# Turned scores of a transformer layer's attention: two key blocks side by side in row halves of TensorE

## The chip, the cores and the metric

The kernel runs on one core of a Trainium2 chip. The metric is device time in microseconds (us), from the start of the program to its end, as the median of a few executions. A TensorE matmul is written here as "128x512": the output has 128 rows and 512 columns; "64*128" in a row of the profile says that the stationary operand has 64 rows and 128 columns. A half-height matmul occupies 64 of the 128 rows of the array, and two of them on different halves can run at the same time.

## The reference, cut to what matters

Two layers, each `x = x + attention(norm(x)) * silu(ffn(norm(x)))`. The change touches only the attention of layer 0: batch 4, sequence 1024, 16 query heads of width 64, 4 key/value heads, softmax taken apart in each of 16 chunks of 64 keys:

```python
def _fixed_split_attention(x, w_q, w_k, w_v, w_o):      # x after a dynamic convolution
    q = (x @ w_q.T).reshape(B, S, NH, HD).transpose(0, 2, 1, 3)
    k, v = ...                                           # NKV = 4 heads, repeated 4 times
    kc = k.reshape(B, NH, C, SPLIT, HD)                  # C = 16 chunks of 64 keys
    scores = jnp.einsum('bhqd,bhckd->bhcqk', q, kc) * scale
    w = jax.nn.softmax(scores, axis=-1)                  # inside each chunk
    chunk_out = jnp.einsum('bhcqk,bhckd->bhcqd', w, vc)
    sum_w = w.sum(axis=-1, keepdims=True)
    combined = (chunk_out * sum_w).sum(axis=2)
    total = sum_w.sum(axis=2)
    out = combined / (total + 1e-09)
    return out.transpose(0, 2, 1, 3).reshape(B, S, NH * HD) @ w_o.T
```

Layer 0's feed-forward part picks one expert of 8 for each batch; layer 1 has a causal attention and a mixture of 16 experts. They stand before and after the stretch that the change touches.

## The kernel before, in words

The program is written engine by engine, with explicit semaphores; nothing reorders it. Layer 0's attention runs in 128 **slots**. Slot h works on one query head of one batch and one half (512) of its queries, the keys being all 1024, in 8 **units** of 128 keys. Every engine runs the same loop over h, and several slots are in flight at once. In the loop's own words, in slot h:

- **TensorE** issues `scores` of slot h+2 (four tiles of 128 queries against 1024 keys, each in two half-height matmuls side by side, leading float16 part only, PSUM banks 0 and 1), `turn_maxima` of slot h+1 (the chunk maxima turned over into bank 7), `turned_scores` of slot h (keys on the rows, queries on the columns, one unit after the other into banks 2 and 3 by turns), `sum_chunks` of slot h-1 (sums of exponentials over each chunk, into bank 7), `spread_inverse` of slot h-1 (their inverses back to all keys, bank 5), `quarter` (one unit of `products`, the multiplication with the values, float32, bank 4, both heads of a pair), and every other slot `queries` (even h) or `project_output` (odd h). In 14 slots `project_shared` projects keys, and in 14 values.
- **VectorE** takes `maxima` of each tile of scores straight from banks 0 and 1 (one instruction of 1024 columns), `invert` of the sums, and `normalize` (four instructions of 1024 columns a slot). `scores` of the next tile waits for the maxima of the one before, since there is one pair of banks.
- **ScalarE** computes `exps`, one 128x512 instruction for each unit, and makes the operands: `q_leading` (the float16 leading part of the queries), `max_rows` (maxima as rows of an operand), `leading_inverse`, `output`, `whole_queries` (even h), `copy_shared` for keys and values.
- **GpSimd** adds up units 0 to 6 of the exponentials (`sum_units`, six instructions a slot, each waiting for the one before) and makes lesser parts: `q_rest`, `two_parts`. In slot h it runs sum_units(h, 1), q_rest(h+3), two_parts(h-1), sum_units(h, 2) to (h, 6). `two_parts` waits for ScalarE's `leading_inverse`, and `sum_chunks` of TensorE waits for the last of the sums.

The turned scores need more than float16 accuracy. Each unit is two full-height matmuls that accumulate: key rows 0 to 63 and 64 to 127 hold the leading part and the rest of the keys (`kst`), against the queries' leading part laid down twice (`qhi`); then the leading keys (`kst2`) against the queries' rest (`q2`), whose further 32 rows hold the maxima, matched with 32 rows of chunk numbers in `kst2`. So one unit is leading x leading, rest x leading, leading x rest, and minus the maximum. Unit u waits for the exponentials of unit u-2, since banks 2 and 3 take turns:

```python
if h * U + u >= 2:
    pe.wait_ge(e_ready, h * U + u - 1)
dst = ps[:, 2 + u % 2, :]
```

The names: `ps` is all of PSUM; `big` in a row is the exponentials or whatever shares their buffers; `att_t` the running sums; `negm` the negated maxima; `zinv`, `zinv_hi`, `zinv_two` the inverses and their parts. Lines of the profile: L1571/L1572 scores, L1582 turn_maxima, L1594/L1595 turned_scores, L1610 sum_chunks, L1620 spread_inverse, L1633 products, L1557 queries, L1734 project_output on TensorE; L741 exps, L733 max_rows, L722/L723 q_leading, L712/L713 whole_queries, L772 leading_inverse, L779 output, L753 to L756 copy_shared of keys on ScalarE; L1099 maxima, L1107 invert, L1113 normalize, L1091 keys_rest on VectorE; L489 sum_units, L471 q_rest, L479 two_parts on GpSimd. A float32 matmul shows as two records.

## Time and profile before

| | us |
|---|---|
| median of three runs (lowest to highest) | 2498.78 (2492.98 to 2500.79) |
| profiled execution, its own time | 2495.93 |
| its span, first to last instruction | 2494.2 |
| TensorE busy | 2373.2 (95% of the span) |
| VectorE busy | 2085.4 (84%) |
| ScalarE busy | 1635.7 (66%) |
| GpSimd busy | 1588.6 (64%) |
| first and last turning of maxima (slot markers, 128 of them) | 102.4 and 1536.7 |

The span is 2494.2 us, and the profiled execution took 2495.93 us, so 1.7 us lie outside the span. The last two figures bound the stretch in which layer 0's attention slots run: one `turn_maxima` for each slot. Shares of busy time are averages over all stages; within the slots TensorE's records follow each other almost without a hole, and what follows is read from single slots.

### The profile page before, as it was taken

How to read it: one execution, taken by the hardware profiler on the slowest of the kernel's cores; microseconds unless marked ns; L12 is line 12 of the kernel's file. 1: busy time of each engine (PE TensorE's matmuls, PEld its weight loads, DVE VectorE, ACT ScalarE, POOL GpSimd, SP SyncE). 2: the span in 40 equal slices, each digit the busy share in tenths (PEclk: the TensorE clock that was granted, in tenths of full speed). 3: DMA queues.
4: the chain of work that ended last, by engine and by line, in shares of the span. 5: the costliest groups of instructions: out<-in, count | busy, mean ns of one | idle time of the engine just before them, and what ended most of it. 6: DMA issues, size and time to landing. Idle time of an engine off the chain costs nothing.

```text
span 2494.2 us, 47898 instructions
## 1 busy us (share of the span) xinstructions
PE 2373.2 (95%) x17448; PEld 1051.3 (42%) x17448; DVE 2085.4 (84%) x2418; ACT 1635.7 (66%) x3041; POOL 1588.6 (64%) x1321
## 2 busy tenths in 40 slices
PE   6889999999999999999999999799999999999997
PEld 3333333333333333333333333566677534343443
DVE  5499999899999999999999998788789866767674
ACT  5577677776667767677766676687888744444442
POOL 1178888778888778887778888421000176766665
PEclk9999999999999999999999999899999999999999
DMA  4000000000000000000000000200000000000000
GB/s 107 0 1 1 1 1 1 1 1 1 1 1 1 1 1 1 1 1 1 1 1 1 1 1 1 69 2 10 2 2 2 2 1 4 8 1 10 1 10 9
DMA packets 29357, 16.55 MB, mean 7 GB/s; under 512 B 8648, under 2 KB 28232, under 8 KB 29128
## 3 DMA queue, kind: packets, MB, share of 16 engines
q1 hardware_dynamic: 29128, 13.49, 2.1%
q8 instruction: 144, 2.36, 0.4%
q14 instruction: 85, 0.70, 0.1%
HBM read 11.39 MB, written 2.10 MB: 5 GB/s over the span
## 4 chain that ended last, share of the span: by engine, by line
PE 76%; DVE 15%; issue 4%; ACT 4%; DMA 0%; POOL 0%; SPq 0%; POOLq 0%; ACTq 0%; DVEq 0%
PE ps L1633 15%; PE ps L1594 8%; PE ps L1595 7%; PE ps L1571 5%; DVE negm L1099 5%; PE ps L1987 5%; PE ps L1846 4%; DVE big L1113 4%; PE ps L1610 2%; PE ps L1696 2%; PE ps L1807 2%; PE ps L1698 2%; PE ps L1697 2%; PE ps L1557 2%; PE ps L1780 2%
## 5 line engine op out<-in xcount | busy, mean ns | idle before, releaser
L489 POOL TENSOR_TENSOR att_t<-att_t,big 128x512 f32<-128x512 f32 x640 | 823.7, 1287 | 80.2 <-ACT big L741 7.8
L741 ACT ACTIVATE big<-ps 128x512 f32<-128x512 f32 x1024 | 575.9, 595 | 319.2 <-PE ps L1595 314.2
L1099 DVE TENSOR_REDUCE negm<-ps 128x16 f32<-128x1024 f32 x512 | 616.9, 1205 | 73.2 <-PE ps L1572 72.6
L1113 DVE TENSOR_TENSOR big<-big,ps 128x1024 f32<-128x1024 f32 x512 | 608.6, 1210 | 3.4 <-PE ps L1620 3.0
L1633 PE MATMUL ps<-big 128*64 128x512 f32 x2048 | 525.7, 614 | 0.0
L1594 PE MATMUL ps<-qhi,kst 128*128 128x512 f16 x1024 | 394.0, 385 | 9.9 <-ACT big L741 9.0
L1595 PE MATMUL ps<-q,kst 128*128 128x512 f16 x1024 | 389.7, 381 | 0.0
L489 POOL TENSOR_TENSOR att_t<-big 128x512 f32<-128x512 f32 x128 | 161.9, 1265 | 187.6 <-PE ps L1610 133.3
L1331 DVE TENSOR_REDUCE neg<-ps 128x2 bf16<-128x1024 f32 (+1 forms) x192 | 181.9, 947 | 78.8 <-PE ps L1812 39.1
L1571 PE MATMUL ps<-kst,qhi 64*128 64x512 f16 x512 | 198.7, 388 | 26.2 <-DVE negm L1099 25.4
L969 ACT ACTIVATE vbd<-ps 128x1024 f32<-128x1024 f32 (+3 forms) x128 | 107.2, 838 | 163.0 <-PE ps L1854 102.6
L1594 PEld LDWEIGHTS ps<-qhi,kst 128*128 128x128 f16 x1024 | 99.6, 97 | 249.7 <-issue 153.5
L1696 PE MATMUL ps<-vbd,big 128*128 128x128 f16 x1024 | 182.3, 222 | 21.8 <-DVE big L1286 21.7
L600 POOL TENSOR_TENSOR att_t<-att_t,vbd 128x1024 f32<-128x1024 f32 (+1 forms) x96 | 173.9, 1812 | 35.2 <-ACT vbd L969 30.2
L733 ACT ACTIVATE q<-ps 32x128 f16<-32x128 f32 x512 | 137.0, 268 | 90.3 <-PE ps L1582 85.8
L1633 PEld LDWEIGHTS ps<-big 128*64 128x64 f32 x2048 | 113.8, 136 | 189.2 <-issue 163.2
L471 POOL TENSOR_TENSOR q<-big,qhi 64x512 f16<-64x512 f32 x128 | 147.3, 1151 | 68.9 <-ACT qhi L723 68.9
L1698 PE MATMUL ps<-vbd,big 128*128 128x128 f16 x1024 | 182.2, 222 | 0.0
L1697 PE MATMUL ps<-big 128*128 128x128 f16 x1024 | 182.2, 222 | 0.0
L1305 DVE SCALAR_TENSOR_TENSOR big<-ps,att_t,big 128x128 f32<-128x128 f32 x508 | 142.6, 343 | 41.4 <-PE ps L1698 41.3
L822 ACT ACTIVATE big<-ps,b_sb 128x512 f32<-128x512 f32 x256 | 161.9, 683 | 15.6 <-DVE big L1286 14.1
L1286 DVE TENSOR_TENSOR big<-big 128x1024 f16<-128x1024 f32 x128 | 160.2, 1252 | 13.8 <-ACT big L829 13.0
(238 smaller groups left out, 4345.9 us busy)
## 6 DMA issues: line engine op xcount, KB each, us to landing
x_sb<-in_L_attn_hidden_states SPq DMA_DIRECT2D x4, 512.0 KB, 4.8
big<-in_L_ffn_W SPq DMA_DIRECT2D x8, 256.0 KB, 2.8
big<-in_L_ffn_w SPq DMA_DIRECT2D x4, 512.0 KB, 5.4
big<-in_L_ffn_w SPq DMA_DIRECT2D x8, 256.0 KB, 6.2
out_x<-x_sb SPq DMA_DIRECT2D x4, 512.0 KB, 3.2
big<-in_L_attn_Wqkv SPq DMA_DIRECT2D x1, 768.0 KB, 7.9
big<-in_L_attn_w_q SPq DMA_DIRECT2D x1, 512.0 KB, 5.5
big<-in_L_attn_w_o SPq DMA_DIRECT2D x1, 512.0 KB, 6.6
```

The source lines that it names most:

```text
L489: last = nc.gpsimd.tensor_tensor(w, e[:, 0] if u == 1 else w, e[:, u], ALU.add)
L741: nc.scalar.activation(weights_of(h)[:, u, :], ps[:, 2 + u % 2, :], ACT.Exp).then_inc(e_ready, 1)
L1099: nc.vector.tensor_reduce(negm[h % 2][:, t, 0:16], s_ps.rearrange("p (u c r) -> p c u r", u=U, c=NCH), mybir.AxisListType.XY, ALU.max, neg ...
L1113: nc.vector.tensor_tensor(e, e, ps[:, 5, :].unsqueeze(1).to_broadcast([P, 2, BANK]), ALU.mult).then_inc(p_ready, 1)
L1331: nc.vector.tensor_reduce(neg1[t // HALF + part][:, t % HALF, :], tiles, AX, ALU.max, negate=True).then_inc(s1_max, 1)
L1571: nc.tensor.matmul(ps[:, 0, :], qhi[i][near(g), tile], kst[near(g), g, 0:BANK], start=True, stop=True)
L1594: nc.tensor.matmul(dst, kst[:, g, u * P:(u + 1) * P], qhi[i][:, cols], start=True, stop=False)
L1595: nc.tensor.matmul(dst, kst2[:, g, u * P:(u + 1) * P], q2[i][:, cols], start=False, stop=True).then_inc(st_psum, 1)
L1633: last = nc.tensor.matmul(ps[m * D:(m + 1) * D, 4, :], V[:, g, u, :], weights_of(2 * k + m)[:, u, :], start=(u == 0), stop=(u == U - 1))
L1696: nc.tensor.matmul(dst, hi, w_hi, start=(f == 0), stop=False)
L1697: nc.tensor.matmul(dst, hi, w_lo, start=False, stop=False)
L1698: last = nc.tensor.matmul(dst, lo, w_hi, start=False, stop=(f == F1 // P - 1))
```

## The change

Turned scores are computed for two units (2v and 2v+1) at once: one on rows 0 to 63 of TensorE, the other on rows 64 to 127, into bank 2 and bank 3. For this `kst` (leading keys), `kst2` (rest of the keys), `qhi` (leading queries) and `q2` (rest of the queries) are each kept whole on both halves of the partitions, and the maxima get an operand of their own on both halves (`maxima_rows`, in the place of a buffer that far keys used), matched with one block of chunk numbers (`chunk_of_key`). A pair of units is four times two half-height matmuls; a pair waits for the exponentials of both units of the pair before (`e_ready`, h * U + 2 * v). ScalarE makes `q_leading` in one 128x512 instruction instead of two of 64x512, `whole_queries` in four instead of two, `max_rows` in eight instead of four, and the keys in four copies for each call (before: four or six); VectorE's `keys_rest` has four instructions instead of two. The maxima are turned by two 64-column float32 matmuls instead of one transpose. The orders of TensorE, ScalarE and VectorE within a slot change too. The diff, cut to its core:

```diff
                     pool.wait_ge(st_psum, (h - 3) * U)
-                nc.gpsimd.tensor_tensor(q2[i][0:D, cols], q_whole[0:D, h % 2], qhi[i][0:D, cols],
+                nc.gpsimd.tensor_tensor(q2[i][:, cols], q_whole[:, h % 2], qhi[i][:, cols],
                                         ALU.subtract).then_inc(q_ready, 1)
 
             def two_parts(h):
...
                     act.wait_ge(q_hi, 2 * k)
-                nc.scalar.mul(q_whole[0:D, 0], ps[0:D, 7, :], SCALE)
-                nc.scalar.mul(q_whole[0:D, 1], ps[D:P, 7, :], SCALE).then_inc(q_copied, 1)
+                for m in range(2):
+                    for rows in rows_of:
+                        last = nc.scalar.mul(q_whole[rows, m], ps[rows_of[m], 7, :], SCALE)
+                last.then_inc(q_copied, 1)
 
             def q_leading(h):
 
...
                     act.wait_ge(st_psum, (h - 3) * U)
-                nc.scalar.copy(qhi[i][0:D, cols], q_whole[0:D, h % 2])
-                nc.scalar.copy(qhi[i][D:P, cols], q_whole[0:D, h % 2]).then_inc(q_hi, 1)
+                nc.scalar.copy(qhi[i][:, cols], q_whole[:, h % 2]).then_inc(q_hi, 1)
 
             def max_rows(h):
 
-                i, cols = q_place(h)
                 act.wait_ge(mt_psum, h + 1)
-                if h >= 4:
-                    act.wait_ge(st_psum, (h - 3) * U)
+                if h >= 2:
+                    act.wait_ge(st_psum, (h - 1) * U)
                 for t in range(HALF):
-                    c0 = cols.start + t * P
-                    last = nc.scalar.mul(q2[i][MROWS, c0:c0 + P], turned[32 * t:32 * t + 32, :], 0.5)
+                    for rows in rows_of:
+                        last = nc.scalar.mul(maxima_rows[rows.start:rows.start + 32, h % 2, t * P:(t + 1) * P],
+                                             turned[32 * t:32 * t + 32, :], 0.5)
                 last.then_inc(mt_ready, 1)
 
...
                         whole = ps[near(kv), 7, :]
-                        nc.scalar.copy(kst[near(kv), kv, cols], whole)
-                        if i:
-                            nc.scalar.copy(far_keys(kv), whole)
-                        last = nc.scalar.copy(kst2[0:D, kv, cols], whole)
+                        for rows in rows_of:
+                            last = nc.scalar.copy(kst[rows, kv, cols], whole)
                     last.then_inc(k_hi, 1)
                 else:
                     act.wait_ge(v_psum, shared_count(what, b, g, i))
...
                     exps(h, 1)
+                if 0 <= h + 3 < SLOTS:
+                    q_leading(h + 3)
+                if here:
                     exps(h, 2)
+                    exps(h, 3)
+                if h % 2 == 0 and pair_left(h) is not None:
+                    output(pair_left(h))
                 if 0 <= h - 1 < SLOTS:
                     leading_inverse(h - 1)
-                if here:
-                    exps(h, 3)
                 if shared_of(h) is not None:
                     copy_shared(h)
                 if here:
                     exps(h, 4)
-                if h % 2 == 0 and pair_left(h) is not None:
-                    output(pair_left(h))
                 if here:
                     exps(h, 5)
...
                 for kv in (g, g + 1):
-                    last = nc.vector.tensor_tensor(kst[far(kv), kv, cols], ps[near(kv), 7, :], kst[near(kv), kv, cols], ALU.subtract)
+                    for rows in rows_of:
+                        last = nc.vector.tensor_tensor(kst2[rows, kv, cols], ps[near(kv), 7, :], kst[near(kv), kv, cols], ALU.subtract)
                 last.then_inc(k_ready, 1)
 
...
                     normalize(h - 1, 0)
-                    normalize(h - 1, 1)
                 if shared_of(h) is not None:
                     keys_rest(h)
+                if late:
+                    normalize(h - 1, 1)
                 fill(h, 2)
                 fill(h, 3)
                 if h % 2 and pair_left(h) is not None and pair_left(h) % (NH // 2) == NH // 2 - 1:
...
                 tile = slice(cols.start + t * P, cols.start + (t + 1) * P)
-                nc.tensor.matmul(ps[:, 0, :], qhi[i][near(g), tile], kst[near(g), g, 0:BANK], start=True, stop=True)
-                nc.tensor.matmul(ps[:, 1, :], qhi[i][far(g), tile], far_keys(g), start=True, stop=True).then_inc(s_psum, 1)
+                for m in range(2):
+                    last = nc.tensor.matmul(ps[:, m, :], qhi[i][rows_of[m], tile], kst[rows_of[m], g, m * BANK:(m + 1) * BANK], start=True,
+                                            stop=True)
+                last.then_inc(s_psum, 1)
 
             def turn_maxima(h):
 
...
                 bank_free(h - 1)
-                nc.tensor.transpose(turned, negm[h % 2][:].rearrange("p a b -> p (a b)"), ident[:]).then_inc(mt_psum, 1)
-
-            def turned_scores(h, u):
+                for m in range(2):
+                    last = nc.tensor.matmul(ps[rows_of[m], 7, 0:P], negm[h % 2][:, 2 * m:2 * m + 2, :].rearrange("p a b -> p (a b)"), ident[:],
+                                            start=True, stop=True)
+                last.then_inc(mt_psum, 1)
+
+            def turned_scores(h, v):
 
                 g = head_of(h)[2]
                 i, cols = q_place(h)
-                if u == 0:
+                if v == 0:
                     pe.wait_ge(mt_ready, h + 1)
                     pe.wait_ge(q_ready, h + 1)
-                if h * U + u >= 2:
-                    pe.wait_ge(e_ready, h * U + u - 1)
-                dst = ps[:, 2 + u % 2, :]
-                nc.tensor.matmul(dst, kst[:, g, u * P:(u + 1) * P], qhi[i][:, cols], start=True, stop=False)
-                nc.tensor.matmul(dst, kst2[:, g, u * P:(u + 1) * P], q2[i][:, cols], start=False,
-                                 stop=True).then_inc(st_psum, 1)
+                if h or v:
+                    pe.wait_ge(e_ready, h * U + 2 * v)
+                for x, y in ((kst, qhi), (kst, q2), (kst2, qhi)):
+                    for m in range(2):
+                        u = 2 * v + m
+                        nc.tensor.matmul(ps[:, 2 + m, :], x[rows_of[m], g, u * P:(u + 1) * P], y[i][rows_of[m], cols],
+                                         start=(x is kst and y is qhi), stop=False)
+                for m in range(2):
+                    nc.tensor.matmul(ps[:, 2 + m, :], chunk_of_key[rows_of[m], :], maxima_rows[rows_of[m], h % 2, :], start=False,
+                                     stop=True).then_inc(st_psum, 1)
 
             def sum_chunks(h):
 
...
                 if here:
-                    turned_scores(h, 2)
-                    turned_scores(h, 3)
+                    turned_scores(h, 1)
+                quarter(h, 2)
                 if shared_of(h) is not None:
                     project_shared(h)
-                quarter(h, 2)
                 if h == SLOTS:
                     turn_x(1, 1)
                 if more:
                     scores(h + 2, 3)
                 if here:
-                    turned_scores(h, 4)
...
```

What stands in a row now, at three places of an ordinary stretch. First TensorE, from the turning of the maxima to the turned scores that follow the second tile of scores, before (L1594/L1595 turned scores, L1571/L1572 scores, L1633 products, L1610 chunk sums):

```order
L1582 MATMUL ps<-ident,negm 128x128
L1594 MATMUL ps<-qhi,kst 128x512
L1595 MATMUL ps<-q,kst 128x512
L1571 MATMUL ps<-kst,qhi 128x512
L1572 MATMUL ps<-big,qhi 128x512
L1633 MATMUL ps<-big 64x512 x2
L1610 MATMUL ps<-att_t,chunk_rows 32x128 x4
L1610 MATMUL ps<-big,chunk_rows 32x128 x4
L1571 MATMUL ps<-kst,qhi 128x512
L1572 MATMUL ps<-big,qhi 128x512
L1594 MATMUL ps<-qhi,kst 128x512
```

The same place in the changed kernel (L1581 turned maxima, L1638 products, L1597/L1600 turned scores of two units, L1568 scores, L1615 chunk sums):

```order
L1581 MATMUL ps<-ident,negm 64x128 x2
L1638 MATMUL ps<-big 64x512 x2
L1597 MATMUL ps<-qhi,kst 128x512 x2
L1597 MATMUL ps<-q,kst 128x512 x2
L1597 MATMUL ps<-qhi,kst 128x512 x2
L1600 MATMUL ps<-wk_dup,row_chunks 128x512 x2
L1568 MATMUL ps<-kst,qhi 128x512 x2
L1638 MATMUL ps<-big 64x512 x2
L1615 MATMUL ps<-att_t,chunk_rows 32x128 x4
L1615 MATMUL ps<-big,chunk_rows 32x128 x4
L1568 MATMUL ps<-kst,qhi 128x512 x2
L1597 MATMUL ps<-qhi,kst 128x512 x2
```

The turning of the maxima has moved ahead of the first products, the first two units stand together before the scores, and the third and fourth come as one group.

Then TensorE in the later part of an even slot, before: spread_inverse (L1620), queries (L1557), two units, scores, products.

```order
L1620 MATMUL ps<-zinv_two,row_chunks 128x128 x4
L1557 MATMUL ps<-hcur_odd,wt 128x512
L1594 MATMUL ps<-qhi,kst 128x512
L1595 MATMUL ps<-q,kst 128x512
L1594 MATMUL ps<-qhi,kst 128x512
L1595 MATMUL ps<-q,kst 128x512
L1571 MATMUL ps<-kst,qhi 128x512
L1572 MATMUL ps<-big,qhi 128x512
L1633 MATMUL ps<-big 64x512 x4
```

And in the changed kernel: a pair of units, queries (L1553), spread_inverse (L1625), scores, a pair of units, products.

```order
L1597 MATMUL ps<-qhi,kst 128x512 x2
L1597 MATMUL ps<-q,kst 128x512 x2
L1597 MATMUL ps<-qhi,kst 128x512 x2
L1600 MATMUL ps<-wk_dup,row_chunks 128x512 x2
L1553 MATMUL ps<-hcur_odd,wt 128x512
L1625 MATMUL ps<-zinv_two,row_chunks 128x128 x4
L1568 MATMUL ps<-kst,qhi 128x512 x2
L1597 MATMUL ps<-qhi,kst 128x512 x2
L1597 MATMUL ps<-q,kst 128x512 x2
L1597 MATMUL ps<-qhi,kst 128x512 x2
L1600 MATMUL ps<-wk_dup,row_chunks 128x512 x2
L1638 MATMUL ps<-big 64x512 x2
```

The queries have moved ahead of spread_inverse, and the scores ahead of the last pair of units.

ScalarE in an even slot, before: three exponentials, leading_inverse (L772), two exponentials, output (L779), one exponential, whole_queries (L712, L713), two exponentials, q_leading (L722, L723) and max_rows (L733) for later slots.

```order
L741 ACTIVATE big<-ps 128x512 x3
L772 ACTIVATE zinv_hi<-zinv,lower 128x128
L741 ACTIVATE big<-ps 128x512 x2
L779 ACTIVATE big<-ps 128x512
L741 ACTIVATE big<-ps 128x512
L712 ACTIVATE big<-ps 64x512
L713 ACTIVATE big<-ps 64x512
L741 ACTIVATE big<-ps 128x512 x2
L722 CAST qhi<-big 64x512
L723 CAST qhi<-big 64x512
L733 ACTIVATE q<-ps 32x128 x4
```

And in the changed kernel (L736 exps, L718 q_leading, L772 output, L765 leading_inverse, L708 whole_queries, L727 max_rows):

```order
L736 ACTIVATE big<-ps 128x512 x2
L718 CAST qhi<-big 128x512
L736 ACTIVATE big<-ps 128x512 x2
L772 ACTIVATE big<-ps 128x512
L765 ACTIVATE zinv_hi<-zinv,lower 128x128
L736 ACTIVATE big<-ps 128x512 x2
L708 ACTIVATE big<-ps 64x512 x4
L736 ACTIVATE big<-ps 128x512 x2
L727 ACTIVATE wk_dup<-ps 32x128 x8
```

leading_inverse now stands behind the fourth exponential and behind output, and the copies of queries and maxima have doubled in number.

## Rows read from the trace of the kernel before

**Rows 1.** The page, span and busy time of each engine.

```profile
span 2494.2 us, 47898 instructions
...
PE 2373.2 (95%) x17448; PEld 1051.3 (42%) x17448; DVE 2085.4 (84%) x2418; ACT 1635.7 (66%) x3041; POOL 1588.6 (64%) x1321
```

**Rows 2.** The chain of waits, 602 to 614 us: start us, us, what.

```profile
602.45 0.11 PE ps L1582
602.55 0.22 PE ps L1594
...
602.99 0.32 PE ps L1571
```

**Rows 3.** Timeline of TensorE, turned maxima two slots apart: start, length, engine, line.

```profile
602.28 0.27 PE L1582 MATMUL ps<-ident,negm 128*128 128x128 f32 x1
...
623.85 0.27 PE L1582 MATMUL ps<-ident,negm 128*128 128x128 f32 x1
```

**Rows 4.** All of L1582, turned maxima: ns min/median/max, first and last start.

```profile
L1582 PE MATMUL ps<-ident,negm x128: 271/273/300, 102.4 to 1536.7; 128*128 128x128 f32 x128
```

**Rows 5.** Timeline of TensorE in one slot: chunk sums, scores, products.

```profile
604.25 0.43 PE L1610 MATMUL ps<-att_t,chunk_rows 128*32 128x128 f32 x8
...
604.49 0.40 PE L1610 MATMUL ps<-big,chunk_rows 128*32 128x128 f32 x8
...
604.83 0.39 PE L1571 MATMUL ps<-kst,qhi 64*128 64x512 f16 x1
...
606.11 1.08 PE L1633 MATMUL ps<-big 128*64 128x512 f32 x4
```

**Rows 6.** Timeline of TensorE, layer 1's turned scores in row halves.

```profile
2010.11 0.39 PE L1846 MATMUL ps<-qhi,kst 64*128 64x512 f16 x2
2010.33 0.38 PE L1846 MATMUL ps<-q,kst 64*128 64x512 f16 x2
```

**Rows 7.** Timeline of ScalarE, slots 602 to 622 us.

```profile
602.59 1.11 ACT L733 ACTIVATE q<-ps 32x128 f16<-32x128 f32 x4 [0.27 <-PE ps L1582]
...
606.28 0.39 ACT L772 ACTIVATE zinv_hi<-zinv,lower 128x128 f16<-128x128 f32 x1
...
619.38 0.59 ACT L779 ACTIVATE big<-ps 128x512 f32<-128x512 f32 x1
...
619.86 0.60 ACT L741 ACTIVATE big<-ps 128x512 f32<-128x512 f32 x1
...
620.46 0.59 ACT L712 ACTIVATE big<-ps 64x512 f32<-64x512 f32 x1
...
621.06 0.59 ACT L713 ACTIVATE big<-ps 64x512 f32<-64x512 f32 x1
```

**Rows 8.** Timeline of GpSimd in one slot: two_parts, sum_units.

```profile
607.29 0.42 POOL L479 TENSOR_TENSOR zinv_two<-zinv,zinv_hi 128x128 f16<-128x128 f32 x1
...
607.67 6.93 POOL L489 TENSOR_TENSOR att_t<-att_t,big 128x512 f32<-128x512 f32 x5
```

**Rows 9.** Timeline: a turned score handed to ScalarE.

```profile
605.37 0.38 PE L1595 MATMUL ps<-q,kst 128*128 128x512 f16 x1
...
605.79 0.60 ACT L741 ACTIVATE big<-ps 128x512 f32<-128x512 f32 x1 [0.98 <-PE ps L1595]
```

**Rows 10.** Timeline: exponentials handed to TensorE, which waits.

```profile
155.95 1.08 ACT L741 ACTIVATE big<-ps 128x512 f32<-128x512 f32 x2
156.59 0.10 PEld L1594 LDWEIGHTS ps<-qhi,kst 128*128 128x128 f16 x1 [1.79 <-ACT big L741]
```

**Rows 11.** Timeline: spread_inverse handed to VectorE, which waits.

```profile
142.74 0.39 PE L1620 MATMUL ps<-zinv_two,row_chunks 128*128 128x128 f16 x4
...
143.16 2.35 DVE L1113 TENSOR_TENSOR big<-big,ps 128x1024 f32<-128x1024 f32 x2 [0.22 <-PE ps L1620]
```

**Rows 12.** Instructions by line: copies and rests of shared keys.

```profile
L1091 DVE TENSOR_TENSOR kst<-ps,kst 64x512 f16<-64x512 f32 x32 | 22.0, 689 | 15.4 <-ACT kst L756 14.7
...
L753 ACT CAST kst<-ps 64x512 f16<-64x512 f32 x32 | 18.6, 580 | 4.9 <-PE ps L1541 3.0
```

37 lines of the change are left out of this document (15 added, 22 removed).

## The prediction

> **What bounds the kernel now.** I read the page first, then the chain of waits inside an ordinary slot, then the timeline of each engine in the same slot. The page shows TensorE busy for 95% of the span and every other engine well below [rows 1]; that is a mean over stages, so the slot decides. There the chain of waits stays on TensorE from one turning of the maxima to the next. It also shows what a change of matmul shape costs: a full-height matmul that follows its like takes 0.22 us, a half-height one that follows a full-height one takes 0.32 [rows 2]. So each change of shape costs 0.10 us. Two slots take 21.57 us, from 602.28 to 623.85 [rows 3], that is 10.79 each. All 128 turnings lie between 102.4 and 1536.7 us [rows 4], 11.29 apart on average: some slots carry extra work (keys, values, the next batch's convolution and norm).
>
> **TensorE's own work.** The stream of turned scores is as long after as before. A unit was two matmuls of 0.22 us; a pair of units is four times two half-height matmuls, and layer 1 already runs this form at 0.22 from one two to the next (2010.11 to 2010.33) [rows 6]. So a slot has 16 x 0.22 before and 4 x 4 x 0.22 after. What falls is the number of shape changes. Before, a slot has 11 of them; after, scores and turned scores have one shape, and the turned maxima have the shape of the products beside them: 9. That takes away 2 x 0.10 = 0.20 us. The turning itself was 0.11 us [rows 2] and is now a float32 matmul in two column halves. Its nearest row is the first half of the chunk sums, which has the same number of columns and precision: 604.25 to 604.49, 0.24 us [rows 5]. Its bounds are 0.11 and 0.24; I take 0.24, plus 0.13. TensorE alone would need 10.79 - 0.20 + 0.13 = 10.72 us a slot, 21.44 for two.
>
> **What the new order makes wait.** GpSimd's five dependent sums take 6.93 us, and two_parts 0.38 before them (607.29 to 607.67) [rows 8]. two_parts waits for ScalarE's leading_inverse, which waits for the chunk sums of the slot before, which wait for GpSimd's last sum: a ring once round each slot. Before, leading_inverse stood behind the third exponential only. From the start of the chunk sums the ring was: 0.58 to the scores (604.25 to 604.83) [rows 5], 0.22 scores, 0.10 shape, 0.43 one unit, 0.17 the rest of the last matmul (0.39 less 0.22) and 0.04 to ScalarE (605.37 + 0.38 to 605.79) [rows 9], 0.49 exponential (605.79 to 606.28), 0.39 leading_inverse [rows 7, 9], 0.09 to GpSimd, 0.38, 6.93, 0.09 back to TensorE: 9.91 us, 0.88 of slack under 10.79. (ScalarE to a waiting TensorE took 0.04: 155.95 + 0.60 to 156.59 [rows 10]; for GpSimd no row of mine shows it, and I take 0.09 each way; at 0.04 the ring is 0.10 shorter.)
>
> After, leading_inverse stands behind the fourth exponential, which comes with a whole pair, and in even slots behind output too, which waits for a product of the values. The even slot: 0.58, 0.22, the pair 0.87, 0.10 shape, 1.08 product to its end [rows 5], 0.04, output 0.48 (619.38 to 619.86), leading_inverse 0.39 [rows 7], 0.09, 0.38, 6.93, 0.09. Sum 11.25 us. The odd slot has no output: 0.58, 0.22, 0.87, 0.21 to ScalarE, two exponentials 0.98, 0.39, 0.09, 0.38, 6.93, 0.09. Sum 10.74, level with TensorE's 10.72. Two slots: 21.99 instead of 21.57, plus 0.42.
>
> **Over the kernel.** 64 such pairs. In about 8 of them (means, centring and variance of the next norm, convolution) VectorE already stretches the slot and hides the wait, so 56 x 0.42 = 23.5 us. Slots with values or keys are odd, and leave the even slot's 11.25 as it is. The keys: VectorE's rests grow from two to four instructions of 0.69 in each of 16 calls, at most 16 x 1.38 = 22 us; ScalarE's copies fall from six to four of 0.58 in 8 calls, at most 8 x 1.16 = 9 us less [rows 12]. Either end assumes that nothing covers it; I take the middle, plus 6. GpSimd's q_rest has twice the rows in as many columns and falls into the time in which it now waits; q_leading loses one instruction of ScalarE, which had idle time there: nothing. The cleared buffers at the start lie beside loads: nothing. Sum plus 29.5: 2495.9, the profiled execution's own time, becomes 2525.4. That execution lies 2.9 below the median of the runs; on the median's scale I forecast 2528 us.
>
> **Rivals.** (a) *Everything is covered; faster.* If leading_inverse comes in time after all, TensorE's 21.44 is the length of two slots: 0.13 x 64 = 8 us less, and up to 9 for the keys, so 2482 to 2491 on the median's scale; with a turning as cheap as 0.11 another 17 less. For it: no other engine is over 84% busy [rows 1], and the chain of before is TensorE alone. Against it: the ring lost all its slack of 0.88 by rows that are measured one by one. It decides if the ring is at least 0.5 shorter in even slots than I add up.
>
> (b) *The two cancel; no change.* The ring does not bind, but in even slots the queries now stand ahead of spread_inverse. From there TensorE needs 0.22 + 0.10 + 0.22 + 0.87 + 0.10 = 1.51 us to the products that want the first normalised units. VectorE needs 0.42 to start (142.74 to 143.16), about 1.18 for one of the two instructions in 2.35 [rows 11], and 0.09 back: 1.69. A wait of 0.18 in every other slot makes 21.62 for two: 64 x 0.05 = 3 us more, 2502. For it: it needs no ring, only this order. Against it: the same as against (a).
>
> (c) *ScalarE decides; slower still.* A pair now fills both banks, so the next pair waits for both exponentials. From the second pair of an even slot to that of the odd one, ScalarE's way is 0.87 + 0.21, 1.08 for two exponentials [rows 10], 0.04, 0.87 + 0.21, 0.98, four copies of queries at 0.60 (620.46 to 621.06), 0.98, eight of maxima at 0.28 (1.11 for four) [rows 7], 1.08, 0.04: 11.00 us, and with TensorE's 10.72 for the other slot 21.72. That is 0.27 under the ring of GpSimd. It decides when its handovers and copies are together more than 0.27 longer; with six handovers 0.12 longer each it is 22.4 for two slots, 56 x 0.83 = 46 plus the keys' 6: 2551. The Trainium skill, "TensorEngine Tiling (Array Packing)", Performance Considerations, warns of this way: tiling speeds up TensorE but not the reading of PSUM, whose copies may become the bottleneck, and its Gotcha 1 says that row tiles write to different banks. No row of before shows such a wait in layer 0, since its banks take turns there; by that rule the sum would be (c)'s, without it the ring's.
>
> **How the numbers follow.** Forecast (the ring of GpSimd binds even slots) 0.55, (a) 0.18, (b) 0.17, (c) 0.10. What a measurement of this kernel can tell from no change is 0.3%, about 7.5 us: 2491 to 2506. Faster: (a) and little else, 0.20. Same: (b), 0.17. Slower: the forecast and (c), 0.63. The likeliest case's own range is 2512 to 2541: the ring with handovers of 0.04 and the keys at minus 9, up to the keys at plus 22. Since cases of both signs hold much, the range reaches from 2486, half of (a), to 2550, most of (c).
>
> **What would show it.** Right: two slots about 22.0 us apart, even ones near 11.25 between the starts of the chunk sums that open and close them; TensorE's weight loads of the chunk sums after even slots waiting for GpSimd, and GpSimd's two_parts idle until leading_inverse, about 1 us in even slots and 0.3 in odd ones; shape changes still 0.10. Wrong in the size: the turned scores in halves at another pace than 0.22, or the turning of the maxima far from 0.24. Wrong in kind: chunk sums that never wait for GpSimd and a chain that stays on TensorE at 10.7 a slot, which is (a); products waiting for VectorE in even slots alone, which is (b); turned scores waiting for exponentials in most slots, which is (c).

## The result, and the profile after

The changed kernel took 2546.86 us (median of four runs, 2545.04 to 2548.16) against 2497.26 us for the kernel before (four runs, 2492.98 to 2500.79): ratio 1.0203, 95% interval 1.019 to 1.0215. It is slower by 49.6 us; the forecast was 2528 us, so the side and the range held and the point was 19 us low.

The page of the changed kernel; span, busy time, then the chain that ended last, and groups of instructions (busy us, mean ns | idle time before them and what ended it):

```profile
span 2545.0 us, 53289 instructions
...
PE 2390.8 (94%) x19880; PEld 1055.7 (41%) x19880; DVE 2109.2 (83%) x2448; ACT 1757.9 (69%) x3537; POOL 1590.6 (63%) x1320
...
PE 68%; DVE 13%; POOL 7%; issue 6%; ACT 5%; DMA 1%; SPq 0%; POOLq 0%; ACTq 0%; DVEq 0%
...
L1107 DVE TENSOR_TENSOR big<-big,ps 128x1024 f32<-128x1024 f32 x512 | 610.4, 1212 | 36.0 <-PE ps L1625 35.5
L1638 PE MATMUL ps<-big 128*64 128x512 f32 x2048 | 547.6, 612 | 13.3 <-DVE big L1107 13.3
```

Against [rows 1] TensorE is 17.6 us busier and the span 50.8 us longer. GpSimd has appeared in the chain. The products (L1638) now wait 13.3 us for VectorE's normalised units, and the normalisations (L1107) wait 35.5 us for TensorE's spread_inverse (L1625). The changed kernel's other lines are L1581 turn_maxima, L1597 and L1600 turned_scores, L1615 sum_chunks, L1553 queries; L736 exps, L765 leading_inverse, L708 whole_queries on ScalarE; L473 two_parts, L483 sum_units on GpSimd.

All turned maxima of the changed kernel, whose first and last start answer to [rows 4]:

```profile
L1581 PEld LDWEIGHTS ps<-ident,negm x512: 132/136/137, 105.5 to 1587.6; 128*64 128x64 f32 x171
```

From the first turning to the last it was 1434.3 us (102.42 to 1536.72) and is 1482.1 (105.47 to 1587.59): 47.8 us more, and 3.0 more ahead of the first. What follows the last is as long as before (957.5 and 957.4 us). So the whole difference lies in layer 0's slots and ahead of them. The 3.0 us ahead are not shown to be the change's: over the edited versions of the changed kernel the first turning came at 104.3 to 107.2 us, and at 106.7 in run 9, which is the kernel before with idle work that starts only behind it. Taken pair by pair the 47.8 split into four parts. An ordinary pair of slots went from 21.57 to 21.98 us; that 0.41, in each of 63 pairs, is 25.8 us. The 14 pairs in which keys are made lost 13.4 us more. The 16 pairs with the next batch's means and convolution lost 6.4 more: three of them went from 22.4 to 24.07 (1.7 each), nine of 22.24 to 23.90 us got 0.9 to 1.3 longer, and four of 23.14 got 0.2 to 0.5 shorter. The remaining 2.2 us lie at the two ends of the stretch.

The timeline of one even slot of the changed kernel, with its neighbours (start, length, engine, line, and in brackets idle time and its releaser):

```profile
1529.52 6.94 POOL L483 TENSOR_TENSOR att_t<-att_t,big 128x512 f32<-128x512 f32 x5
...
1535.39 1.08 PE L1638 MATMUL ps<-big 128*64 128x512 f32 x4
1536.51 0.43 PE L1615 MATMUL ps<-att_t,chunk_rows 128*32 128x128 f32 x8
...
1543.88 0.39 PE L1581 MATMUL ps<-ident,negm 128*64 128x128 f32 x4
...
1546.24 1.08 PE L1638 MATMUL ps<-big 128*64 128x512 f32 x4
1547.25 0.42 PE L1615 MATMUL ps<-att_t,chunk_rows 128*32 128x128 f32 x8
...
1551.10 0.43 POOL L473 TENSOR_TENSOR zinv_two<-zinv,zinv_hi 128x128 f16<-128x128 f32 x1 [0.92 <-ACT zinv_hi L765]
1551.24 1.12 PE L1553 MATMUL ps<-hcur_odd,wt 128*128 128x512 f32 x2
...
1552.20 0.39 PE L1625 MATMUL ps<-zinv_two,row_chunks 128*128 128x128 f16 x4
1552.40 2.40 ACT L708 ACTIVATE big<-ps 64x512 f32<-64x512 f32 x4
...
1552.62 2.35 DVE L1107 TENSOR_TENSOR big<-big,ps 128x1024 f32<-128x1024 f32 x2 [0.37 <-PE ps L1625]
...
1553.39 0.38 PE L1600 MATMUL ps<-wk_dup,row_chunks 64*128 64x512 f16 x2
1553.99 1.08 PE L1638 MATMUL ps<-big 128*64 128x512 f32 x4 [0.22 <-DVE big L1107]
...
1554.95 0.44 PE L1581 MATMUL ps<-ident,negm 128*64 128x128 f32 x4
...
1558.48 0.42 PE L1615 MATMUL ps<-att_t,chunk_rows 128*32 128x128 f32 x8
```

Three things are to be seen. The chunk sums stand 11.23 us apart (1547.25 to 1558.48), the length forecast for the ring of an even slot (11.25), and two_parts sat idle for ScalarE 0.92 us. Those that close an even slot come 0.05 after GpSimd's last sum (1529.52 + 6.94 to 1536.51) and 1.12 after the product before them; the others come 1.01 after it (1546.24 to 1547.25). So the ring makes TensorE wait 0.11. The products began at 1553.99, 0.60 after the last turned score; with the pace of 0.22 and the shape change of 0.10 they could have begun 0.32 after it (in the odd slot 1542.66 to 1542.97), so they waited 0.28. And the turned maxima came 0.96 after the products' start, where the odd slot has 0.91 (1542.97 to 1543.88); in other even slots it is up to 1.07 (600.38 to 601.45). The last is the tail of a wait that no bracket names here; a run below does.

So after this profile I had two causes of nearly one length for the ordinary pair, the ring that was forecast and the products' wait of rival (b), and what would be left without either is not to be read from this trace. Hence experiments that take one away at a time. Whole times are compared with care: the stage after layer 0, which no edit touches, took between 953 and 962 us over these runs, so the sum of the slots (first to last turning, 1482.1 after) is the sharper measure. In every run the measured ratio is to the kernel before of the same chip.

### The profile page after: what moved, and what is told of

It reads as the page before. It is cut to its first block, busy times and chain, and to the rows that moved or that the text cites. A ratio compares the mean times of both kernels' runs of the same rounds, so it can differ in the third digit from the quotient of the medians.

```text
span 2545.0 us, 53289 instructions
## 1 busy us (share of the span) xinstructions
PE 2390.8 (94%) x19880; PEld 1055.7 (41%) x19880; DVE 2109.2 (83%) x2448; ACT 1757.9 (69%) x3537; POOL 1590.6 (63%) x1320
## 4 chain that ended last, share of the span: by engine, by line
PE 68%; DVE 13%; POOL 7%; issue 6%; ACT 5%; DMA 1%; SPq 0%; POOLq 0%; ACTq 0%; DVEq 0%
PE ps L1638 12%; PE ps L1597 8%; POOL att_t L483 6%; PE ps L1987 4%; PE ps L1568 4%; PE ps L1851 4%; DVE big L1107 4%; PE ps L1600 3%; DVE negm L1093 2%; PE ps L1701 2%; PE ps L1553 2%; PE ps L1615 2%; PE ps L1703 2%; PE ps L1702 2%; PE ps L1812 2%
## 5 line engine op out<-in xcount | busy, mean ns | idle before, releaser
L483 POOL TENSOR_TENSOR att_t<-att_t,big 128x512 f32<-128x512 f32 x640 | 825.2, 1289 | 83.0 <-ACT big L736 9.6
L736 ACT ACTIVATE big<-ps 128x512 f32<-128x512 f32 x1024 | 555.9, 595 | 299.8 <-PE ps L1600 294.9
L1107 DVE TENSOR_TENSOR big<-big,ps 128x1024 f32<-128x1024 f32 x512 | 610.4, 1212 | 36.0 <-PE ps L1625 35.5
L1638 PE MATMUL ps<-big 128*64 128x512 f32 x2048 | 547.6, 612 | 13.3 <-DVE big L1107 13.3
L1597 PE MATMUL ps<-qhi,kst 64*128 64x512 f16 x2048 | 392.4, 380 | 17.5 <-ACT big L736 17.2
L727 ACT ACTIVATE wk_dup<-ps 32x128 f16<-32x128 f32 x1024 | 274.0, 268 | 25.4 <-PE ps L1581 14.5
L483 POOL TENSOR_TENSOR att_t<-big 128x512 f32<-128x512 f32 x128 | 162.3, 1268 | 137.2 <-ACT big L736 99.8
L1568 PE MATMUL ps<-kst,qhi 64*128 64x512 f16 x1024 | 199.3, 386 | 31.2 <-DVE negm L1093 30.9
L962 ACT ACTIVATE vbd<-ps 128x1024 f32<-128x1024 f32 (+3 forms) x128 | 107.2, 838 | 160.3 <-PE ps L1859 100.8
L1701 PE MATMUL ps<-vbd,big 128*128 128x128 f16 x1024 | 181.6, 221 | 22.4 <-DVE big L1282 22.3
L1597 PE MATMUL ps<-q,kst 64*128 64x512 f16 x1024 | 195.3, 378 | 0.0
L1600 PE MATMUL ps<-wk_dup,row_chunks 64*128 64x512 f16 x1024 | 195.3, 378 | 0.0
L465 POOL TENSOR_TENSOR q<-big,qhi 128x512 f16<-128x512 f32 x128 | 148.5, 1160 | 74.3 <-ACT qhi L718 74.3
L1638 PEld LDWEIGHTS ps<-big 128*64 128x64 f32 x2048 | 113.1, 136 | 175.0 <-issue 143.4
L1597 PEld LDWEIGHTS ps<-qhi,kst 64*128 64x128 f16 x2048 | 99.8, 94 | 202.0 <-issue 104.0
```

The source lines that it names most:

```text
L483: last = nc.gpsimd.tensor_tensor(w, e[:, 0] if u == 1 else w, e[:, u], ALU.add)
L727: last = nc.scalar.mul(maxima_rows[rows.start:rows.start + 32, h % 2, t * P:(t + 1) * P], turned[32 * t:32 * t + 32, :], 0.5)
L736: nc.scalar.activation(weights_of(h)[:, u, :], ps[:, 2 + u % 2, :], ACT.Exp).then_inc(e_ready, 1)
L1107: nc.vector.tensor_tensor(e, e, ps[:, 5, :].unsqueeze(1).to_broadcast([P, 2, BANK]), ALU.mult).then_inc(p_ready, 1)
L1568: last = nc.tensor.matmul(ps[:, m, :], qhi[i][rows_of[m], tile], kst[rows_of[m], g, m * BANK:(m + 1) * BANK], start=True, stop=True)
L1597: nc.tensor.matmul(ps[:, 2 + m, :], x[rows_of[m], g, u * P:(u + 1) * P], y[i][rows_of[m], cols], start=(x is kst and y is qhi), stop=False)
```

## The experiments

**1. leading_inverse first.** ScalarE's leading_inverse stands ahead of output again.

```diff
-                if h % 2 == 0 and pair_left(h) is not None:
-                    output(pair_left(h))
                 if 0 <= h - 1 < SLOTS:
                     leading_inverse(h - 1)
+                if h % 2 == 0 and pair_left(h) is not None:
+                    output(pair_left(h))
```

> The changed kernel with one swap in ScalarE's even slots: leading_inverse ahead of output. Theory 1 (the ring through GpSimd's sums alone sets the even slots, next comes TensorE with the products' wait for VectorE): the even ring falls from 11.2 to 10.7 us, two ordinary slots from 21.97 to 21.6, 64 pairs: about 21 us less, 2526. Theory 2 (ring and ScalarE's way from queries and maxima to the next pair are nearly level): the pair stops at about 21.8, some 10 us less, 2536, and turned scores of the odd slots now wait for the exponentials. Theory 3 (the ring does not matter): 2547, two slots 21.97.

Measured: 2536.00 us (four runs), ratio 1.0163 (1.0146 to 1.018); sum of the slots 1469.8, which is 12.3 less. But the ordinary pair went only from 21.98 to 21.87. The gain lies elsewhere: twelve pairs with means or convolution got 0.5 to 0.7 shorter each (24.07 to 23.54, 24.44 to 23.90), 6.5 us together, and one pair at the start 1.6. In each of the twelve it is one instruction of VectorE that got shorter. The tiny scaling behind a mean, in the changed kernel and in this run, beside GpSimd's sums:

```profile
552.43 2.68 POOL L483 TENSOR_TENSOR att_t<-att_t,big 128x512 f32<-128x512 f32 x2
...
554.23 0.91 DVE L1010 TENSOR_SCALAR stat<-stat 128x8 f32<-128x8 f32 x1
```

```profile
548.56 2.69 POOL L483 TENSOR_TENSOR att_t<-att_t,big 128x512 f32<-128x512 f32 x2
...
550.90 0.37 DVE L1010 TENSOR_SCALAR stat<-stat 128x8 f32<-128x8 f32 x1
```

It ends 0.02 to 0.03 us after a sum of GpSimd in both (the sums end at 555.11 and 551.25). The centring went from 1.78 to 1.25 us, the convolution's step from 1.80 to 1.28, the variance's scaling from 0.90 to 0.36. The swap let GpSimd's sums start 0.55 us sooner against the slot, so VectorE's work between two buffers of SBUF met another place in them, and the scores behind it waited less for their maxima. That is not the ring. In ordinary slots the ring is level with something else: the two turnings around the products' wait stand 11.07 us apart with the swap as without, the other two 10.80 instead of 10.91.

**2. One of GpSimd's sums less.** The last of the five dependent sums is left out (the sum of the exponentials lacks one unit), 1.4 us off the ring.

```diff
-                last.then_inc(sum_step if u < SUMMED - 1 else sum_ready, 1)
+                last.then_inc(sum_step if u < SUMMED - 2 else sum_ready, 1)
...
-                    sum_units(h, 6)
```

> The changed kernel; GpSimd's last sum of each slot (unit 6) is left out, so its exponentials are missing in the chunk totals. The ring is 1.4 us shorter in every slot, nothing else is. Theory 1 (ring alone): two ordinary slots 21.6, about 21 us less than the changed kernel. Theory 2: 21.75, about 14 us less, with turned scores waiting for exponentials. Theory 3 (ring does not matter): no change.

Measured: 2540.72 us, ratio 1.0184 (1.0164 to 1.0205); sum of the slots 1476.9, 5.2 less; ordinary pair 21.86, the same as in run 1, although 1.4 us went out of the ring. Taking the ring away returns 0.1 of the 0.41. The twelve pairs of run 1 returned nothing (24.07 to 24.05, 23.51 to 23.50), and the scaling in them kept its 0.90 us. So the ring does not decide in the slots with VectorE's extra work either.

**3. Half of the maxima's copies.** Four of ScalarE's eight max_rows copies are left out, so one half of the operand's rows holds no maxima.

```diff
-                    for rows in rows_of:
+                    for rows in rows_of[:1]:
```

> The changed kernel; of max_rows' eight copies four are left out (those for rows 64 to 127; odd units get no maxima). ScalarE has 1.1 us less work in every slot, right before the exponentials. Theories 1 and 2 (the ring binds first): no change, 2547, two ordinary slots 21.97. Rival c of the prediction (ScalarE decides): at least 0.5 us less for two slots, 30 us or more less.

Measured: 2540.87 us, ratio 1.0185 (1.0165 to 1.0205); ordinary pair 21.98, unchanged. 7.0 us less over the slots, 4.8 of it in the first four, where the pipeline fills, and 2.1 in three pairs with the centring (24.79 to 24.08), where the chunk sums of the changed kernel wait 0.77 us for these copies (0.79 before the change). The Trainium skill, "TensorEngine Tiling (Array Packing)", Performance Considerations, warns that the reading of PSUM may become the bottleneck once tiling has packed TensorE. For the evictions of the maxima no ordinary slot of this run bears that out, but run 8 does in the old order; for the copies of the queries runs 5 and 7 do.

**4. Both 1 and 3.**

> Both: leading_inverse ahead of output, and four of max_rows' eight copies left out (odd units get no maxima). Theory 1 (after the ring only TensorE and VectorE's normalising): the same as the swap alone. Theory 2 (ScalarE's way is next): another 0.15 us less for two slots than the swap alone, 21.65, some 10 us below it, about 2526.

Measured: 2531.21 us, ratio 1.0146 (1.0126 to 1.0167); ordinary pair 21.86. The slots' sum is 1464.5, 17.6 less than after; 12.3 and 7.0 make 19.3, so the two add up but for 1.7, and again nearly all of it outside the ordinary slots.

**5. spread_inverse ahead of the queries.** TensorE's order of before at this one place.

```diff
-                if pair_asked(h) is not None:
-                    queries(h)
                 if late:
                     spread_inverse(h - 1)
+                if pair_asked(h) is not None:
+                    queries(h)
```

> The changed kernel with one edit: in TensorE's order the spreading of the inverses (spread_inverse) stands ahead of the pair's queries again, in even slots, as it stood before the change. Theory A (two bars level: the ring through GpSimd's sums, 11.23 us from the chunk sums of an even slot to those of the odd one, and the wait of the products for VectorE's normalised unit, 0.28 us and a tail): the edit takes away the products' wait of 0.28 us but makes spread_inverse itself wait for VectorE's inverses, which stand behind the output and leading_inverse of ScalarE; two ordinary slots 22.2 to 22.5 us in place of 21.98, the whole near 2570 us. Rival B (the products' wait alone costs the time, the ring has slack): the wait goes and nothing takes its place, two ordinary slots 21.6 to 21.7 us, the whole near 2530 us.

Measured: 2563.8 us, ratio 1.0275 (1.0237 to 1.0313), 17 us slower than after; ordinary pair 22.39 (22.50 in five of them). The products' wait is gone, and rival B, that nothing takes its place, is out. The timeline of one even slot of this run shows what did:

```profile
1544.61 0.43 POOL L473 TENSOR_TENSOR zinv_two<-zinv,zinv_hi 128x128 f16<-128x128 f32 x1 [0.93 <-ACT zinv_hi L765]
1545.09 0.40 PE L1625 MATMUL ps<-zinv_two,row_chunks 128*128 128x128 f16 x4 [0.27 <-POOL zinv_two L473]
1545.33 1.08 PE L1553 MATMUL ps<-hcur_odd,wt 128*128 128x512 f32 x2
...
1546.45 2.40 ACT L708 ACTIVATE big<-ps 64x512 f32<-64x512 f32 x4 [0.51 <-PE ps L1553]
...
1548.99 0.44 PE L1581 MATMUL ps<-ident,negm 128*64 128x128 f32 x4 [0.39 <-ACT big L708]
```

spread_inverse waits for two_parts, as expected. The last row was not expected by either theory: the turned maxima wait for ScalarE's four copies of the queries. Queries and turned maxima share bank 7 of PSUM (turn_maxima calls bank_free, which waits for the copies).

**6. Half of the added rests.** Two of keys_rest's four subtractions are left out, and their place is cleared once at the start.

```diff
-                    for rows in rows_of:
+                    for rows in rows_of[:1]:
```

> The changed kernel with two of the four subtractions of each keys_rest left out (the rest of the keys stays zero in the upper half of the rows, so that part of the scores is computed from zeros). It measures what the doubled rest of the keys costs in the slots that make keys. Theory A (the slots with extra work are bound by the engines beside TensorE): the intervals of the slots that make keys get 0.7 to 1.4 us shorter for each of the 16 calls that is not covered, 5 to 20 us in all, the whole 2527 to 2542 us. Rival (the doubled rests lie beside other work): the whole within 3 us of 2547, the intervals unchanged.

Measured: 2534.35 us, ratio 1.0157 (1.0127 to 1.0186); sum of the slots 1467.1, 15.0 less than after. Of these, 13.3 lie in the 14 pairs that make keys: 4.0 in the second pair of all, where the pipeline fills, and most of the others 0.8 each (24.82 to 24.01; one from 25.01 to 23.92). Another 1.2 lie in four pairs without keys, where a pause of GpSimd (last section) went away. The change doubled 32 subtractions to 64 of 0.69 us each, 22 us of VectorE [rows 12]; 13 of the 22 are paid.

**7. Both 1 and 5.**

> The changed kernel with two edits: leading_inverse stands ahead of the output on ScalarE, and spread_inverse ahead of the queries on TensorE. Rival B, in its form that the only thing left after the earlier run with leading_inverse first was the products' wait: two ordinary slots 21.5 us, 0.35 us less than that run's 21.87, the whole near 2515 us. Theory A: the inverses come 0.6 us sooner than without the first edit but are still asked for before the queries have covered them, so spread_inverse waits; two ordinary slots 21.9 to 22.1 us, the whole 2540 to 2550 us.

Measured: 2544.6 us, ratio 1.0198 (1.0168 to 1.0228); ordinary pair 22.12. Rival B is out for good. TensorE now waits for nothing in an even slot but this:

```profile
1508.49 0.38 PE L1625 MATMUL ps<-zinv_two,row_chunks 128*128 128x128 f16 x4
...
1508.76 1.10 PE L1553 MATMUL ps<-hcur_odd,wt 128*128 128x512 f32 x2
...
1509.89 2.40 ACT L708 ACTIVATE big<-ps 64x512 f32<-64x512 f32 x4 [0.24 <-PE ps L1553]
...
1510.97 1.08 PE L1638 MATMUL ps<-big 128*64 128x512 f32 x4
...
1512.44 0.44 PE L1581 MATMUL ps<-ident,negm 128*64 128x128 f32 x4 [0.39 <-ACT big L708]
```

Undisturbed, the turned maxima would start 0.91 after the products, at 1511.88; they start at 1512.44, 0.56 later, 0.15 after the copies end (1512.29). From the queries to the turned maxima it is 3.68 us here and 3.66 in run 5. That is a third wait. Theory A's numbers held (21.9 to 22.1 us for the pair, 2540 to 2550 for the whole), but not its reason: the spreading of the inverses did not wait here at all.

**8. Pairs in the old order.** Turned scores in row halves, but the order of TensorE, ScalarE and VectorE as in the kernel before; a few of the moved steps:

```diff
+                if 0 <= h + 3 < SLOTS:
+                    q_leading(h + 3)
                 if 0 <= h + 1 < SLOTS:
                     max_rows(h + 1)
...
+                if here:
+                    exps(h, 3)
                 if shared_of(h) is not None:
```

> The turned scores in pairs by row halves, with keys and queries on both halves, but with the order of TensorE, ScalarE and VectorE as it was before the change: what the rest of the change (the moved steps) is worth. Theory A, by laying the durations of the rows end to end in that order: about 11.7 us a slot, 23.4 us for two ordinary slots, the whole near 2640 us, because a pair of turned scores needs both banks at once and waits for both evictions of the maxima. Rival (the order is of no weight, the pairs alone set the time): two ordinary slots 21.9 to 22.1 us, the whole 2540 to 2555 us.

Measured: 2763.08 us, ratio 1.1073 (1.1041 to 1.1106). The order has weight, so the rival is out; but the expected 2640 was 123 us low. An ordinary pair took 26.18 us. What the sum of durations had missed stands in the timeline:

```profile
1417.21 0.44 PE L1580 MATMUL ps<-ident,negm 128*64 128x128 f32 x4
...
1417.70 2.23 ACT L727 ACTIVATE wk_dup<-ps 32x128 f16<-32x128 f32 x8 [1.09 <-PE ps L1580]
...
1420.07 0.43 PE L1614 MATMUL ps<-att_t,chunk_rows 128*32 128x128 f32 x8 [1.09 <-ACT wk_dup L727]
```

The chunk sums wait 1.09 us in each slot for the eight copies of the maxima, which lie in bank 7 too, and the pairs wait for exponentials (0.28 to 0.42 each). From the third pair of slots on TensorE idles 123 us at the chunk sums and 53 us for exponentials. So ScalarE decides here, as in rival (c), but mostly at a place that (c) did not name, the chunk sums' bank. The moved steps of the change are what keeps the kernel out of it: they are worth 216 us.

**9 and 10. The same idle work on VectorE, before and after.** One scaling of 128x384 values a slot that nobody reads.

```diff
                     normalize(h - 2, 2)
+                if here_v(h):
+                    nc.vector.tensor_scalar(idle_dst[:], idle_src[:], 2.0, 1.0, ALU.mult, ALU.add)
```

> The kernel before with one idle instruction of VectorE more in each of layer 0's 128 slots (a scaling of 128x384 float32 values that nobody reads), standing behind the normalisation of the third unit. It measures how much more work VectorE takes in the kernel before until the slot gets longer. The instruction is expected to take 0.25 to 0.45 us, 32 to 58 us in all. Theory A (before, VectorE has slack in the ordinary slots, after it has hardly any in the even ones): here the kernel pays less than a third of that, up to 15 us over before. Rival (VectorE sets the pace in both): it pays all of it, 32 to 58 us over before.

> The changed kernel with the same idle instruction of VectorE more in each of layer 0's slots. Theory A: in the even slots it stands ahead of what TensorE waits for, or close to it, so the kernel pays half of it and more: 15 to 50 us over the changed kernel, 2562 to 2597 us, and at least 10 us more than the kernel before pays for the same. Rival (VectorE has as much room as before, and the slots with more work of VectorE got longer for another reason): it pays the same as the kernel before within 5 us.

Measured: the kernel before with it 2520.13 us, ratio 1.0096 (1.0067 to 1.0125); the changed kernel with it 2587.8, ratio 1.0367 (1.0337 to 1.0397). The instructions by line, ns min/median/max, of the one and of the other:

```profile
L1248 DVE TENSOR_SCALAR idle_dst<-idle_src x128: 345/894/1440, 117.7 to 1574.7; 128x384 f32<-128x384 f32 x128
```

```profile
L1243 DVE TENSOR_SCALAR idle_dst<-idle_src x128: 343/380/1470, 117.5 to 1640.7; 128x384 f32<-128x384 f32 x128
```

The instruction has no fixed length (last section), so its busy time has to be read off: 105.3 us before, 87.5 after. The slots' sum grew by 24.8 us before, 24% of it, and by 40.8 after, 47%. So after the change less is left beside TensorE for the same work. That bears out that less is left, but not cleanly. The expected 0.25 to 0.45 us an instruction was too low, and the kernel before paid 23.5 us for it, where theory A had at most 15. And the scaling also got in the way of GpSimd's sums (6.94 us for the five, 7.13 to 7.16 in 43 slots of run 10), which are the ring.

**11 and 12. Half of the inversion.** VectorE inverts half of the columns (0.55 us instead of 0.96); the other half of the inverses is zero. Run 12 has run 1's edit too.

```diff
-                nc.vector.reciprocal(zinv[:], z_ps).then_inc(zinv_ready, 1)
+                nc.vector.reciprocal(zinv[:, 0:64], z_ps[:, 0:64]).then_inc(zinv_ready, 1)
```

> The changed kernel with VectorE inverting only half of the sums' columns in layer 0 (the other half of the inverses stays zero, so half of the weights are left unnormalised at zero): 0.4 to 0.5 us of VectorE less in each slot, ahead of the normalised unit for which the products wait in even slots. It takes away the products' wait and leaves the ring through GpSimd's sums as it is, since leading_inverse stands behind the output there. Theory A (ring and products' wait lie level): two ordinary slots stay at the ring's 21.9 to 22.0 us, and only the slots with more work of VectorE get shorter: 2535 to 2546 us. Rival B (the products' wait alone decides in ordinary slots): 21.5 us, the whole 2515 to 2525 us.

> The same half of the inverses left out, and leading_inverse ahead of the output on ScalarE (the edit of the run that had two ordinary slots at 21.87 us). It takes away both waits. Theory A: two ordinary slots come down to TensorE's own 21.5 us, 0.35 to 0.4 less than with either edit alone, the whole 2503 to 2520 us. Rival (a third bar stands right behind the two, ScalarE's way of 10.9 us a slot): two ordinary slots stay at 21.8 us or more, the whole 2525 to 2536 us.

Measured: run 11 2542.23 us, ratio 1.0191 (1.0161 to 1.022), ordinary pair 21.92; run 12 2532.78 us, ratio 1.0153 (1.0123 to 1.0182), ordinary pair 21.83. Run 11 is where theory A had it. Run 12 is not: 21.5 was expected and the pair stayed. The rival's number came true (21.8 us or more), but not by ScalarE's way of a whole slot. The timeline of one even slot of run 12, whose pair took 21.93 (L1582 turned maxima, L1554 queries, L1626 spread_inverse, L1639 products, L1108 normalize):

```profile
610.66 0.39 PE L1582 MATMUL ps<-ident,negm 128*64 128x128 f32 x4
...
618.01 1.13 PE L1554 MATMUL ps<-hcur_odd,wt 128*128 128x512 f32 x2
...
618.97 0.39 PE L1626 MATMUL ps<-zinv_two,row_chunks 128*128 128x128 f16 x4
619.17 2.40 ACT L709 ACTIVATE big<-ps 64x512 f32<-64x512 f32 x4
...
619.39 2.35 DVE L1108 TENSOR_TENSOR big<-big,ps 128x1024 f32<-128x1024 f32 x2 [0.76 <-PE ps L1626]
...
620.76 1.08 PE L1639 MATMUL ps<-big 128*64 128x512 f32 x4 [0.22 <-DVE big L1108]
...
621.83 0.44 PE L1582 MATMUL ps<-ident,negm 128*64 128x128 f32 x4
...
632.59 0.39 PE L1582 MATMUL ps<-ident,negm 128*64 128x128 f32 x4
```

VectorE had become free earlier, and it simply sat idle longer: 0.76 us before the normalisation where the changed kernel has 0.37, in both cases released by spread_inverse. From spread_inverse to the products it is 1.79 us here (618.97 to 620.76) and 1.79 in the changed kernel (1552.20 to 1553.99). My reading in the expectations of runs 11 and 12, that the products wait because VectorE comes late, was wrong; the releaser in brackets had said so already. The wait comes from TensorE's own order: spread_inverse stands 1.51 us ahead of products that need 1.79 after it. The odd slot is 10.76 us (621.83 to 632.59). The even one is 11.17; take from it the 0.28 of the products and the 0.17 by which the turned maxima are late (1.07 after the products, not 0.90), and 10.72 are left. TensorE's own two slots are 21.48, against 21.44 forecast.

**What the runs say together.** In an ordinary pair of the changed kernel two costs of like size lie side by side over TensorE's 21.48. One is GpSimd's ring, 11.23 and 10.74, together 21.97. It is the longer one and sets the pair, by a wait of 0.11. (The 10.74 of the odd slot is not the ring's mark: it stays in run 2, where the ring is 1.4 us shorter. There ring and TensorE are level.) The other is a row of two waits in the even slot, both made by putting the queries between others: spread_inverse now comes too short before the products (0.28), and the queries' four copies end too short before the turned maxima (0.05 to 0.17); 21.83 to 21.93 by run 12, 21.86 by runs 1 and 2. So either would cost most of the 0.41 by itself. Taking away the ring gains about 0.1 a pair (runs 1 and 2), moving spread_inverse back alone loses 0.4 (run 5). No run takes both away, so that the pair would then fall to 21.48 is worked out and not measured. That the turned maxima wait for the copies is shown by name only in runs 5 and 7; in the changed kernel and in run 12 it is read from the copies' end, 0.15 and 0.26 us ahead of the turned maxima, and a delay of issue after the products' wait was not ruled out. No version beat the kernel before, and by an estimate from these numbers the waits alone would not make up for it: with every wait of the pair gone the slots would win 0.09 a pair (21.57 less 21.48), 6 us, and the doubled rests of the keys cost 13. Queries a pair of units earlier, with spread_inverse and leading_inverse in their old places, would be the order to try for the waits; it was not tried.

## Why the prediction was right, and where it missed

**TensorE's own work** was right: turned scores in halves kept the pace of 0.22, a shape change cost 0.10 (products 0.32 after a turned score, where like follows like at 0.22), the turning of the maxima took 0.22 to 0.24 to the next start. 21.44 forecast, 21.48 left when the waits are taken off run 12's pair.

**The ring's lengths**: even 11.25 forecast, 11.23 seen; odd 10.74 and 10.74, but the odd figure proves nothing, since run 2 has it with a shorter ring; two_parts idle 0.92 (about 1 forecast) and 0.43 in odd slots (0.3). The chunk sums do wait for GpSimd, 0.11 us in the ordinary even slot and longer in a few (this row of the changed kernel):

```profile
629.60 0.43 PE L1615 MATMUL ps<-att_t,chunk_rows 128*32 128x128 f32 x8 [0.22 <-POOL att_t L483]
```

**That the ring alone binds the ordinary slot** was half right. The ring sets the pair, and the number came out (21.98). What was wrong is that it stands alone: the next bound lies at 21.86, 0.11 below, and not at TensorE's 21.44, so without the ring the pair would still have lost 0.29 of the 0.41. That second cost is rival (b), dismissed with 21.62. Its mechanism was described rightly, and its term was mis-sized: from the start of the normalisation to the products I had 1.27 us (1.18 for the instruction, 0.09 for the way back). Measured are 1.37 (1552.62 to 1553.99); the page gives 1.21 for one normalisation, so 0.16 are the way back. That makes the wait 0.28 instead of 0.18. And the prediction had no term for the turned maxima waiting for the queries' copies, although it had their length (2.40) in rival (c); it looked for ScalarE's wait at the turned scores alone. Rival (c) as put is rejected by run 3 for the changed order; in the old order of run 8 ScalarE does decide, more by the maxima's copies in bank 7 than by the exponentials.

**The keys** were forecast at 6 us, the middle of -9 and +22; their 14 pairs lost 13.4, and run 6 returns 13.3 in them. The middle assumed that half was covered by other work. In slots where VectorE stretches the slot, 13 of 22 us were not.

**Slots taken as covered** were the other miss. About 8 pairs with means, centring, variance and convolution were counted at nothing, because VectorE hides the wait there. There are 16 of them; they pay the pair's 0.41 like the others (63 pairs instead of 56, 2.3 us) and another 6.4 us beyond it. The ring is not the reason in the twelve that got longer, since run 2 leaves them as they are. The scores wait for VectorE's maxima there, 1.04 us at the longest in a pair with a mean where it was 0.25 before, and part of that is VectorE's SBUF work held up by GpSimd's sums: the scaling, 0.30 us before the change and 0.91 after. Run 1, which shifts the sums, returns 6.5 us of it. The order has its part too, as run 5 took the pair with the mean from 23.51 to 22.50; how the rest divides stays open.

**The start** was counted at nothing, and the profiled execution was 3.0 us longer ahead of the first turning; that lies within what the first turning moves from version to version, so neither is shown.

Added up pair by pair: the ordinary 0.41 in 63 pairs 25.8 (23.5 forecast), keys 13.4 (6), means and convolution 6.4 (0), the ends of the stretch 2.2 (0), ahead of it 3.0 (0), together 50.8, the difference of the spans.

## What to carry to other kernels

Where two waits of nearly one length lie side by side, removing one shows hardly anything; a forecast that finds one of them may get the number right and the cause half right, so list every chain that passes the moved step and compare their lengths before giving one of them all the weight. When an instruction is put between two others on the engine that sets the pace, ask of both neighbours who stands behind them: the consumer of the one it delays, and the owner of the buffer it fills. Work beside the critical engine is not free because the slot is long: ask which chain made it long, and whether the new work is on it. And an edit can return time without touching the chain that it was aimed at: look for instructions whose length changed before giving the gain to the chain.

## What the runs showed of the hardware

A VectorE instruction between two buffers of SBUF, 128x384 float32, took 0.35 us alone and up to 1.44 beside GpSimd's sums. One such place in the kernel before with the idle scaling (run 9):

```profile
608.77 6.94 POOL L492 TENSOR_TENSOR att_t<-att_t,big 128x512 f32<-128x512 f32 x5
...
613.65 1.21 DVE L1116 TENSOR_TENSOR big<-big,ps 128x1024 f32<-128x1024 f32 x1
614.78 1.14 DVE L1248 TENSOR_SCALAR idle_dst<-idle_src 128x384 f32<-128x384 f32 x1
```

It could have ended at 615.13 and ended at 615.92, just after GpSimd's five sums (615.71). So it was everywhere in that run: the 103 scalings that started while GpSimd worked ended 0.21 to 0.35 us after the instruction of GpSimd beside which they started, and the other 25 took 0.35 us. The kernel's own work between SBUF buffers behaves alike (run 1: 0.91 or 0.37 us for 128x8). The kernel's own VectorE work of the ordinary slot, which reads PSUM, keeps its length beside the same sums (1.21 us here, as everywhere). The Trainium skill, "SBUF — State Buffer", Who interferes with whom, says that a scaling of this kind can take a pair of ports that VectorE shares with GpSimd, and that whoever comes second is blocked for the whole instruction. The trace agrees on the row above. Not expected either: in seven slots of the changed kernel, each eight after the last (3, 11, up to 51), one of GpSimd's dependent sums began 0.43 to 0.50 us after the one before had ended, where 0.14 is usual. Two ordinary pairs behind such a pause took 22.26 and 22.27 us; in run 6 no slot has it and they took 21.97. Its cause stays open. One of them:

```profile
622.31 1.27 POOL L483 TENSOR_TENSOR att_t<-att_t,big 128x512 f32<-128x512 f32 x1
624.02 5.52 POOL L483 TENSOR_TENSOR att_t<-att_t,big 128x512 f32<-128x512 f32 x4 [0.44 <-POOL att_t L483]
```
